# Moved loads, weights in two arrays, and eight low planes made by GpSimd

## The chip, the cores and the metric

The kernel runs on the 8 cores of one Trainium2 chip. Each core computes 512 of the 4096 output rows; the cores exchange nothing. The metric is the device time of the slowest core in microseconds (us). TensorE is called PE, VectorE DVE, ScalarE ACT, GpSimd POOL; SP is the queue from which every DMA of this kernel is issued.

## The reference

For x of 4096 x 512 and an adjacency matrix of 4096 x 4096:

```python
h = relu(layernorm(x))
q = h @ W_q.T + b_q;  k = h @ W_k.T + b_k;  v = h @ W_v.T + b_v
z = (q @ k.T) / sqrt(512) * adj
z = where(z == 0, -10000, z)
out = x + relu(softmax(z, axis=1) @ v)
```

## The kernel before

The kernel never forms q and k. It first makes M = W_q.T W_k (with terms for the biases), then G = M h.T for the core's own 512 rows, and the scores are G against the turned h of all rows. Likewise the softmax weights P multiply h itself, and W_v is applied once at the end. All large products run in float16 pairs: a number is split into a high plane (cast to float16) and a low plane (what the cast left), and each product is three matmuls (high-high, low-high, high-low).

**Tiles and units.** The 4096 rows are 32 tiles of 128 rows, loaded four at a time: `load_x(g)` brings tiles 4g to 4g+3 (1 MB). Eight tiles are a group. A unit n (0 to 15) is one group (n // 4) against one block of 128 own rows (n % 4). For each unit there are two half scores on PE (`score(n, 0)`, `score(n, 1)`, 12 matmuls each, L467), an evacuation and masking on DVE (`evacuate` L815, `find_bias` L823 to L837), `exp` and `high_p` on ACT (L644, L655), `low_p` on DVE (L842), a transpose of the two planes of P by DMA (`turn_p`, L327), and `weigh(n)` on PE (24 matmuls, L480), whose result `add_o` adds up on DVE. `load_adj(n)` brings the unit's 512 KB of adjacency into one of four buffers (L301).

**Planes of h.** For a tile t, `row_stats` and `moments` on DVE give mean and variance; the inverse root is found by three Newton steps on POOL (`roots(b)` for four tiles, L401 to L409). `rectify` and `high_h` on ACT make the high plane, `low_h` the low plane. For t below `POOL_LOW_FROM` (16) DVE makes the low plane (L788), ACT rectifies as soon as the mean is known (L610) and scales in `high_h` (L620). From 16 on, POOL makes it (L413), and ACT applies mean and scale together (L613, then the cast L622) once the roots are done. `turn_h(t)` transposes the planes of tiles t and t+1 by DMA into `h_turned` (L318). The scores of unit 4 need tiles 8 to 11 (`score(4, 0)`) and tiles 12 to 15 (`score(4, 1)`).

**What sets the order.** Each engine's program is written out by hand, and engines wait for each other by semaphores. SP issues all loads and transposes in one written order; where it waits for a plane, all that stands behind waits too. On PE, after the six half scores of units 0 to 3 that follow `turn_h(6)`, come `weigh(0)`, `weigh(1)`, `score(4, 0)`, `weigh(2)`, `score(4, 1)`, and from unit 5 on both halves of a score and then the weighing of the unit two before.

**The end.** On DVE, unit 15 runs `evacuate(15, 1)`, `find_bias(15)`, `add_o(12)`, `add_sum(14)`, `low_p(15)`, and then `add_o(13)`, `low_o(0)`. PE's `turn_o(0)` (L494) waits for `add_o(12)`, and `turn_o(1)` for `low_o(0)`.

Of the kernel before, what the change touches and what calls it, by code (L numbers as in the profile page):

```python
# [49 lines left out]
W_COLS = 2 * DIM + 2  # L50
# [11 lines left out]
POOL_LOW_FROM = 16  # L62
# [3 lines left out]
def adj_preln_attention(nc, x, adj_t, w_rows, wv_t, bv, out):  # L66
    ctx = ExitStack()
    with ctx:
# [210 lines left out]
        def _(sp):  # L279
# [103 lines left out]
        def _(pool):  # L383
# [31 lines left out]
            for b in range(1, 6):  # L415
                roots(b)
# [171 lines left out]
        def _(act):  # L588
            sc = nc.scalar

            def square(i, w, j, e):
# [142 lines left out]
        def _(dve):  # L734
# [350 lines left out]
```

## Time and profile before

| | us |
|---|---|
| median of 3 runs (233.13 to 234.43) | 233.88 |
| the profiled execution's own time | 233.43 |
| its span, slowest core (core 5) | 231.6 |
| spans of the 8 cores | 227.0 to 231.6 |
| PE busy, of the span | 219.3 (95%) |
| DVE busy | 157.1 (68%) |
| ACT busy | 106.2 (46%) |
| POOL busy | 48.3 (21%) |

The page is that of the slowest core; the other cores run the same program on other data, and can be read in the same views. The time is 1.8 us more than the span of the slowest core (233.43 against 231.6). A timeline row gives start, duration, engine, line, output and inputs, the number of instructions merged, and in brackets how long the engine sat idle before and what ended that. PEclk is the granted share of PE's clock.

### The profile page before, as it was taken

To read this page: it belongs to the slowest core of one execution; us is meant where nothing else is said; L and a number is where in the kernel's file an instruction comes from. 1 tells how busy PE (TensorE), PEld (TensorE's weight loads), DVE (VectorE), ACT (ScalarE), POOL (GpSimd) and SP (SyncE) were. 2 spreads that over 40 slices of the span, in tenths; PEclk is the share of its full clock that TensorE was granted. 3 is DMA by queue.
4 is the path that set the end of the run, shared out by engine and by line. 5 is a ranking of instruction groups with operands and counts; after the bars stand their busy time and mean duration, and the time that the engine had idled before them with its cause. 6 is when DMAs were issued, how large, how long until landed. Compare 5 with 4: busy or idle time off the path is not lost.

```text
span 231.6 us, 3068 instructions; the slowest of 8 cores (227.0 to 231.6 us)
## 1 busy us (share of the span) xinstructions
PE 219.3 (95%) x1038; PEld 107.0 (46%) x1038; DVE 157.1 (68%) x338; ACT 106.2 (46%) x182; POOL 48.3 (21%) x115
## 2 busy tenths in 40 slices
PE   8999799989959999999999999999999999799993
PEld 7323374744424444444444444444444444345672
DVE  0289846969989598689885864636485964653533
ACT  2439639258749305849353719264452404231000
POOL 1000030050080017927733084130000000000000
PEclk9999979999988999999999999999999999999999
DMA  4899985779999994199987998949177075331211
GB/s 118 237 378 282 181 248 192 147 176 325 279 204 269 208 183 118 37 238 159 281 193 141 241 238 184 227 90 200 22 161 171 10 120 184 61 65 28 91 43 47
DMA packets 72287, 39.26 MB, mean 169 GB/s; under 512 B 67152, under 2 KB 67408, under 8 KB 71120
## 3 DMA queue, kind: packets, MB, share of 16 engines
q1 hardware_dynamic: 72272, 39.07, 74.4%
q8 instruction: 8, 0.13, 0.2%
q14 instruction: 7, 0.06, 0.1%
HBM read 21.24 MB, written 1.05 MB: 96 GB/s over the span
## 4 chain that ended last, share of the span: by engine, by line
PE 71%; DMA 12%; DVE 9%; ACT 3%; SPq 2%; issue 1%; ACTq 0%
PE o_bank L480 34%; PE z_bank L467 28%; DMA h_turned<-h_all 5%; DMA h_all<-x 4%; PE z_bank L506 4%; DMA pT<-p_pair 4%; DVE h_all L788 2%; DVE s_buf L829 2%; PE o_bank L449 2%; PE z_bank L480 1%; SPq L318 1%; DVE stats L745 1%; DVE mask L823 1%; DVE s_buf L815 1%; PE ht_bank L449 1%
## 5 line engine op out<-in xcount | busy, mean ns | idle before, releaser
L480 PE MATMUL o_bank<-h_all,pT 128*128 128x512 f16 (+1 forms) x384 | 84.6, 378 | 2.8 <-DMA pT<-p_pair 2.8
L467 PE MATMUL z_bank<-h_turned,g_pair 128*128 128x512 f16 x384 | 85.8, 379 | 0.8 <-DMA h_turned<-h_all 0.8
L480 PEld LDWEIGHTS o_bank<-h_all,pT 128*128 128x128 f16 x384 | 37.9, 99 | 46.6 <-DMA pT<-p_pair 3.3
L467 PEld LDWEIGHTS z_bank<-h_turned,g_pair 128*128 128x128 f16 x384 | 37.1, 98 | 47.1 <-issue 2.4
L644 ACT ACTIVATE s_buf<-s_buf,exp_bias,kappa 128x1024 f32<-128x1024 f32 x16 | 19.9, 1241 | 61.8 <-DVE neg_exp_bias L837 61.8
L815 DVE SCALAR_TENSOR_TENSOR s_buf<-z_bank,q_bias,adj_buf 128x512 f32<-128x512 f32 x32 | 23.6, 747 | 23.6 <-PE z_bank L467 23.5
L842 DVE TENSOR_TENSOR p_pair<-s_buf,p_pair 128x1024 f16<-128x1024 f32 x16 | 19.7, 1230 | 11.2 <-ACT p_pair L655 11.1
L413 POOL TENSOR_TENSOR h_all<-r_buf,h_all 128x512 f16<-128x512 f32 x16 | 20.7, 1305 | 29.6 <-ACT h_all L622 29.4
L745 DVE BATCH_NORM_STATS2 stats<-h_all 128x6 f32<-128x512 f32 x32 | 20.5, 681 | 2.2 <-DMA h_all<-x 2.1
L401 POOL TENSOR_TENSOR newton<-rstd 128x4 f32<-128x4 f32 x21 | 6.3, 298 | 71.6 <-DVE rstd L738 70.5
L613 ACT ACTIVATE r_buf<-h_all,shift,rstd 128x512 f32<-128x512 f32 x16 | 12.9, 809 | 11.5 <-POOL shift L409 11.5
L829 DVE CUSTOM_DVE_ANT_0 s_buf<-s_buf,mask,z_max 128x1024 f32<-128x1024 f32 x12 | 17.0, 1414 | 0.4
L655 ACT CAST p_pair<-s_buf 128x1024 f16<-128x1024 f32 x16 | 16.7, 1046 | 0.5
L430 PE MATMUL z_bank<-h_turned 128*128 128x512 f32 x32 | 15.5, 612 | 0.9 <-DMA h_turned<-w_rows 0.9
L823 DVE TENSOR_SCALAR mask<-s_buf,masked_z 128x1024 f32<-128x1024 f32 x16 | 12.7, 792 | 0.5
L622 ACT CAST h_all<-r_buf 128x512 f16<-128x512 f32 x16 | 9.9, 619 | 1.4
L856 DVE SCALAR_TENSOR_TENSOR o_sum<-o_sum,fade,o_bank 128x512 f32<-128x512 f32 (+1 forms) x12 | 8.6, 718 | 2.7 <-PE o_bank L480 2.7
L610 ACT ACTIVATE r_buf<-h_all,neg_mean 128x512 f32<-128x512 f32 x12 | 8.3, 712 | 4.7 <-DVE neg_mean L754 4.7
L430 PEld LDWEIGHTS z_bank<-h_turned 128*128 128x128 f32 x32 | 5.6, 189 | 10.3 <-issue 8.2
L506 PE MATMUL z_bank<-wv_pair,o_pair 128*128 128x512 f16 (+1 forms) x48 | 9.9, 352 | 0.3 <-issue 0.3
L662 ACT ACTIVATE o_pair<-ht_bank 128x512 f16<-128x512 f32 (+1 forms) x4 | 2.2, 539 | 16.3 <-PE ht_bank L494 16.3
L620 ACT ACTIVATE h_all<-r_buf,rstd 128x512 f16<-128x512 f32 x12 | 8.3, 717 | 2.5 <-POOL shift L409 1.9
(110 smaller groups left out, 182.5 us busy)
## 6 DMA issues: line engine op xcount, KB each, us to landing
adj_buf<-adj_t SPq DMA_DIRECT2D x16, 512.0 KB, 4.8
h_all<-x SPq DMA_DIRECT2D x7, 1024.0 KB, 12.8
h_turned<-w_rows SPq DMA_DIRECT2D x1, 1026.0 KB, 12.9
h_all<-x SPq DMA_DIRECT2D x2, 512.0 KB, 10.5
wv_all<-wv_t SPq DMA_DIRECT2D x1, 1024.0 KB, 7.0
wv_all<-x SPq DMA_DIRECT2D x1, 1024.0 KB, 5.6
out<-wv_all SPq DMA_DIRECT2D x3, 256.0 KB, 2.5
h_turned<-w_rows SPq DMA_DIRECT2D x1, 513.0 KB, 7.6
```

Source lines behind the costliest of these rows:

```text
L413: gp.tensor_tensor(h_pair[:, t, LO, :], r_of(t), h_pair[:, t, HI, :], ALU.subtract).then_inc(pool_lo_ready, 1)
L430: mm = pe.matmul(m_bank[d][:, :], wq_all[:, e, d * P:(d + 1) * P], wk_all[:, e, :], start=(e == 0), stop=(e == KC - 1))
L467: mm = pe.matmul(tile_runs(z_bank[i % Z_BANKS][:, :]), g_pair[:, b, k, c * P:(c + 1) * P], hT[:, k_group % 2, half, :, a, k, :], start=(k ...
L480: mm = pe.matmul(bank[:, cols], pT[n % 2][:, b, j, :], h_pair[:, GROUP_TILES * k_group + j, a, cols], start=(j == 0 and m == 0), stop=(j = ...
L506: mm = pe.matmul(y_bank[n][:, cols], o_pair[c % 2][:, a, k, :], wv_pair[:, b, k, cols], start=(k == 0 and m == 0), stop=(k == KC - 1 and m ...
L644: sc.activation(s_buf[n % S_BUFS][:, :], s_buf[n % S_BUFS][:, :], ACT.Exp, bias=exp_bias[:, n:n + 1], scale=kappa[:, 0:1], accum_out=p_sum ...
L655: sc.copy(p_pair[n % 2][:, 0, :], s_buf[n % S_BUFS][:, :]).then_inc(p_hi_ready, 1)
L745: v.bn_stats(stats[:, t, :], h_all[:, t, :]).then_inc(stats_ready, 1)
L815: v.scalar_tensor_tensor(out=s_buf[n % S_BUFS][:, cols], in0=z_bank[i % Z_BANKS][:, :], scalar=q_bias[:, n % QT:n % QT + 1], in1=adj_buf[n ...
L823: v.tensor_scalar(mask[:, :], s_buf[n % S_BUFS][:, :], 0.0, masked_z[:, 0:1], ALU.is_equal, ALU.mult).then_inc(mask_ready, 1)
L829: v.tensor_tensor_reduce(out=s, in0=s, in1=mask[:, :], scale=1.0, scalar=LOWEST if n < QT else z_max[:, n - QT:n - QT + 1], op0=ALU.add, o ...
L842: v.tensor_tensor(p_pair[n % 2][:, 1, :], s_buf[n % S_BUFS][:, :], p_pair[n % 2][:, 0, :], ALU.subtract).then_inc(p_lo_ready, 1)
```

## The change

- **Loads.** `load_x(2)` and `load_adj(0)` stand behind `turn_h(0)` and `turn_h(2)` in SP's order, where they stood ahead. Ahead of `turn_p(0)` there now stand `load_adj(2)`, `load_adj(3)` and `load_x(4)`, where there stood `load_adj(2)`, `load_x(5)` to `load_x(7)` and `load_adj(3)`. `load_x(5)` comes behind `turn_p(1)`, `load_adj(5)` moves behind `turn_h(10)`, `load_x(6)` goes into unit 4 and `load_x(7)` into unit 5.
- **Weights.** One array of 1026 columns becomes two of 513 (W_k with b_q, W_q with b_k), each loaded by its own DMA; partition p takes row e * 128 + p where it took row 4p + e.
- **Low planes.** `POOL_LOW_FROM` is 8. POOL makes the low planes of tiles 8 to 15, between `roots(2)`, `roots(3)` and `roots(4)`, and ACT's `rectify` of these tiles waits for the roots. DVE has eight `low_h` fewer.
- **The end.** In unit 15 `add_o(12)` stands ahead of `find_bias(15)`.

SP's order from the load of tiles 12 to 15 (the first row) on, before; `h_turned<-h_all` are the transposes of h, `pT<-p_pair` those of P, `h_all<-x` loads of four tiles each, and the number behind adj_buf is the buffer, so 0 and 1 are units 4 and 5:

```order
L301 DMA adj_buf2<-adj_t 128x1024
L296 DMA h_all<-x 128x2048 x3
L301 DMA adj_buf3<-adj_t 128x1024
L327 DMA_TRANSPOSE pT0<-p_pair0 128x16x128
L301 DMA adj_buf0<-adj_t 128x1024
L327 DMA_TRANSPOSE pT1<-p_pair1 128x16x128
L301 DMA adj_buf1<-adj_t 128x1024
L318 DMA_TRANSPOSE h_turned<-h_all 128x16x128 x2
L327 DMA_TRANSPOSE pT0<-p_pair0 128x16x128
L318 DMA_TRANSPOSE h_turned<-h_all 128x16x128 x2
```

And the same stretch of the changed kernel:

```order
L295 DMA adj_buf2<-adj_t 128x1024
L295 DMA adj_buf3<-adj_t 128x1024
L290 DMA h_all<-x 128x2048
L321 DMA_TRANSPOSE pT0<-p_pair0 128x16x128
L295 DMA adj_buf0<-adj_t 128x1024
L321 DMA_TRANSPOSE pT1<-p_pair1 128x16x128
L290 DMA h_all<-x 128x2048
L312 DMA_TRANSPOSE h_turned<-h_all 128x16x128 x2
L295 DMA adj_buf1<-adj_t 128x1024
L321 DMA_TRANSPOSE pT0<-p_pair0 128x16x128
L312 DMA_TRANSPOSE h_turned<-h_all 128x16x128 x2
```

Ahead of the first transpose of P stand one load of x and two of adjacency where there were three and two. Between the second one and the transposes of tiles 8 to 11 stands a load of x where there was one of adjacency, and that one now stands ahead of the third transpose of P.

DVE's order in unit 15 before, from the second evacuation on (`o_sum` with `o_bank0` is `add_o(12)`, `p_pair1` is `low_p(15)`, `o_bank1` is `add_o(13)`, `o_pair0` is `low_o(0)`):

```order
L815 SCALAR_TENSOR_TENSOR s_buf1<-z_bank1,q_bias,adj_buf3 128x512
L823 TENSOR_SCALAR mask<-s_buf1,masked_z 128x1024
L829 ISA s_buf1,z_max<-s_buf1,mask,z_max 128x1024
L829 ISA z_max 128x1
L835 TENSOR_SCALAR exp_bias<-z_max,neg_kappa 128x1
L837 TENSOR_SCALAR neg_exp_bias<-z_max,kappa 128x1
L856 SCALAR_TENSOR_TENSOR o_sum<-o_sum,fade,o_bank0 128x512
L865 SCALAR_TENSOR_TENSOR run_sum<-run_sum,fade,p_sum 128x1
L842 TENSOR_TENSOR p_pair1<-s_buf1,p_pair1 128x1024
L856 SCALAR_TENSOR_TENSOR o_sum<-o_sum,fade,o_bank1 128x512
L872 SCALAR_TENSOR_TENSOR o_pair0<-ht_bank,o_pair0 128x512
```

And in the changed kernel:

```order
L814 SCALAR_TENSOR_TENSOR s_buf1<-z_bank1,q_bias,adj_buf3 128x512
L855 SCALAR_TENSOR_TENSOR o_sum<-o_sum,fade,o_bank0 128x512
L822 TENSOR_SCALAR mask<-s_buf1,masked_z 128x1024
L828 ISA s_buf1,z_max<-s_buf1,mask,z_max 128x1024
L828 ISA z_max 128x1
L834 TENSOR_SCALAR exp_bias<-z_max,neg_kappa 128x1
L836 TENSOR_SCALAR neg_exp_bias<-z_max,kappa 128x1
L864 SCALAR_TENSOR_TENSOR run_sum<-run_sum,fade,p_sum 128x1
L841 TENSOR_TENSOR p_pair1<-s_buf1,p_pair1 128x1024
L855 SCALAR_TENSOR_TENSOR o_sum<-o_sum,fade,o_bank1 128x512
L871 SCALAR_TENSOR_TENSOR o_pair0<-ht_bank,o_pair0 128x512
```

One addition moved up by five instructions; the mask, the maximum and all behind them stand one instruction later.

The diff at its core:

```diff
-W_COLS = 2 * DIM + 2
+W_COLS = DIM + 1
-POOL_LOW_FROM = 16
+POOL_LOW_FROM = 8
...
             def load_w(i):
                 es = W_PARTS[i]
-                sp.dma_start(w_all[:, es, :], w_rows[:, es, :]).then_inc(w_loaded[i], 16)
-
-            def load_first_w():
-                for cols in (slice(0, DIM), slice(DIM, W_COLS)):
-                    sp.dma_start(w_all[:, 0, cols], w_rows[:, 0, cols]).then_inc(w_loaded[0], 16)
+                for w, rows in enumerate((wk_rows, wq_rows)):
+                    sp.dma_start(w_all[:, es, w, :], rows.rearrange("(e p) d -> p e d", p=P)[:, es, :]).then_inc(w_loaded[i], 16)
...
-            for b in range(1, 6):
+            for b in range(1, 3):
+                roots(b)
+            for t in range(8, 12):
+                low_h(t)
+            roots(3)
+            for t in range(12, 16):
+                low_h(t)
+            for b in range(4, 6):
                 roots(b)
             for t in range(16, 24):
                 low_h(t)
...
                     for t in TURN_IN.get(n, ()):
                         turn_h(t)
+                if n in (QT, QT + 1):
+                    load_x(n + 2)
...
                 evacuate(n, 1)
+                if n == UNITS - 1:
+                    add_o(n - 3)
                 find_bias(n)
-                add_o(n - 3)
+                if n < UNITS - 1:
+                    add_o(n - 3)
```

## Rows read from the trace of the kernel before

**Rows 1.** The page: busy time, share of the span and instructions by engine
```profile
PE 219.3 (95%) x1038; PEld 107.0 (46%) x1038; DVE 157.1 (68%) x338; ACT 106.2 (46%) x182; POOL 48.3 (21%) x115
```

**Rows 2.** The cores: span, mean granted clock
```profile
core 1: 231.4 us, clock 0.993
core 5: 231.6 us, clock 0.984
core 7: 227.0 us, clock 0.998
```

**Rows 3.** Timeline of core 1, PE: start, us, line, tiles, count, [idle before, releaser]
```profile
30.78 1.46 PE L449 MATMUL o_bank<-h_turned,o_sum 128*128 128x256 f16 x6 [0.93 <-DVE o_sum L793]
...
49.45 15.71 PE L467 MATMUL z_bank<-h_turned,g_pair 128*128 128x512 f16 x72 [0.76 <-DMA h_turned<-h_all]
66.63 10.53 PE L480 MATMUL o_bank<-h_all,pT 128*128 128x512 f16 x48 [1.47 <-DMA pT<-p_pair]
78.30 2.75 PE L467 MATMUL z_bank<-h_turned,g_pair 128*128 128x512 f16 x12 [1.14 <-DMA h_turned<-h_all]
```

**Rows 4.** Chain of core 1: start, us, what
```profile
81.05 5.18 PE o_bank L480 x24
86.23 7.77 PE z_bank L467 x36
```

**Rows 5.** Chain of core 5: start, us, what
```profile
47.91 2.78 PE z_bank L467 x12
...
86.44 7.77 PE z_bank L467 x36
```

**Rows 6.** Timeline of core 5, PE
```profile
29.01 1.31 PE L449 MATMUL o_bank<-h_turned,o_sum 128*128 128x256 f16 x9 [1.55 <-DMA h_turned<-h_all]
...
66.45 12.22 PE L480 MATMUL o_bank<-h_all,pT 128*128 128x512 f16 x48 [2.83 <-DMA pT<-p_pair]
```

**Rows 7.** SP's queue of core 1, at the first transpose of P
```profile
59.74 4.90 SPq L327 DMA_TRANSPOSE pT<-p_pair  x1
```

**Rows 8.** The page: packets in all; issues by tile, KB, us to landing
```profile
DMA packets 72287, 39.26 MB, mean 169 GB/s; under 512 B 67152, under 2 KB 67408, under 8 KB 71120
adj_buf<-adj_t SPq DMA_DIRECT2D x16, 512.0 KB, 4.8
...
wv_all<-x SPq DMA_DIRECT2D x1, 1024.0 KB, 5.6
...
pT<-p_pair SPq DMA_TRANSPOSE x16, 4.5
```

**Rows 9.** DMA of core 5 from 73 to 82 us, transposes only
```profile
DMA packets 7749, 1.95 MB, mean 217 GB/s; under 512 B 7749, under 2 KB 7749, under 8 KB 7749
```

**Rows 10.** Stretches of core 5: us, busy by engine, granted clock, DMA share, GB/s
```profile
48.60:62.00 13.40, 13.40 (x64) 6.06 (x63) 11.42 (x20) 10.15 (x15) 2.04 (x10) 1.00 0.94 290
29.00:33.40 4.40, 4.39 (x25) 3.17 (x26) 2.65 (x7) 1.55 (x3) 2.04 (x11) 0.61 0.78 229
66.40:78.70 12.30, 12.25 (x49) 5.24 (x50) 11.70 (x21) 10.02 (x14) 2.70 (x7) 0.86 1.13 242
```

**Rows 11.** Timeline of core 5, DVE: the mask of two units
```profile
54.58 0.75 DVE L823 TENSOR_SCALAR mask<-s_buf,masked_z 128x1024 f32<-128x1024 f32 x1
...
97.48 1.33 DVE L823 TENSOR_SCALAR mask<-s_buf,masked_z 128x1024 f32<-128x1024 f32 x1
```

**Rows 12.** POOL's low planes by line: ns min/median/max, first and last start
```profile
L413 POOL TENSOR_TENSOR h_all<-r_buf,h_all x16: 1147/1158/2139, 93.9 to 154.8; 128x512 f16<-128x512 f32 x16
```

**Rows 13.** Timeline of core 5, the end
```profile
201.36 0.74 DVE L856 SCALAR_TENSOR_TENSOR o_sum<-o_sum,fade,o_bank 128x512 f32<-128x512 f32 x1
202.16 0.66 PE L494 MATMUL ht_bank<-ident,o_sum 128*128 128x128 f32 x4 [1.40 <-DVE o_sum L856]
206.10 0.68 DVE L872 SCALAR_TENSOR_TENSOR o_pair<-ht_bank,o_pair 128x512 f16<-128x512 f32 x1
207.83 0.60 PE L494 MATMUL ht_bank<-ident,o_sum 128*128 128x128 f32 x4
```

More of the change, by code:

```diff
@@ L138, in adj_preln_attention @@
         hT = h_turned[:, 0:2 * H_TURNED].rearrange("p (b h t s k n) -> p b h t s k n", b=2, h=2, t=QUAD, s=2, k=KC)
-        w_all = h_turned[:, H_TURNED:H_TURNED + 2 * KC * W_COLS].bitcast(F32).rearrange("p (k n) -> p k n", k=KC)
-        wk_all, wq_all = w_all[:, :, 0:DIM], w_all[:, :, DIM:2 * DIM]
-        b_cols = [w_all[:, :, 2 * DIM + j] for j in range(2)]
+        w_all = h_turned[:, H_TURNED:H_TURNED + 4 * KC * W_COLS].bitcast(F32).rearrange("p (k w n) -> p k w n", k=KC, w=2)
+        wk_all, wq_all = w_all[:, :, 0, 0:DIM], w_all[:, :, 1, 0:DIM]
+        b_cols = [w_all[:, :, j, DIM] for j in range(2)]
         m_pair = o_sum[:, :, :].rearrange("p t n -> p (t n)").bitcast(F16).rearrange("p (s k n) -> p s k n", s=2, k=KC)
@@ L329, in turn_p @@
                                        ).then_inc(p_moved[n % 2], 16)
-            load_first_w()
+            load_w(0)
             load_w(1)
@@ L336, in _ @@
             load_x(1)
+            turn_h(0)
+            turn_h(2)
             load_adj(0)
             load_x(2)
-            turn_h(0)
-            turn_h(2)
+            load_adj(1)
             load_x(3)
-            load_adj(1)
-            load_x(4)
             turn_h(4)
@@ L346, in _ @@
             load_adj(2)
-            load_x(5)
-            load_x(6)
-            load_x(7)
             load_adj(3)
+            load_x(4)
             turn_p(0)
@@ L353, in _ @@
             turn_p(1)
-            load_adj(5)
+            load_x(5)
             turn_h(8)
             turn_h(10)
+            load_adj(5)
             turn_p(2)
@@ L591, in square @@
             def square(i, w, j, e):
-                act.wait_ge(w_loaded[w_part(e)], w_sum(e))
+                act.wait_ge(w_loaded[w_part(e)], 32)
                 if i >= 4:
@@ L776, in add_u @@
             def add_u(e):
-                dve.wait_ge(w_loaded[w_part(e)], w_sum(e))
+                dve.wait_ge(w_loaded[w_part(e)], 32)
                 if e == 0:
@@ L982, in _ @@
             low_p(0)
-            low_h(8)
             row_stats(12)
@@ L991, in _ @@
             find_bias(2)
-            for t in range(9, 12):
-                low_h(t)
             low_p(2)
@@ L1064 @@
     x, adj = given["x"], given["adj"]
-    w_rows = _np.concatenate([given["L0_gnn_W_k"], given["L0_gnn_W_q"], given["L0_gnn_b_q"][:, None],
-                              given["L0_gnn_b_k"][:, None]], axis=1).reshape(P, KC, W_COLS)
-    shared = {"w_rows": w_rows, "wv_t": given["L0_gnn_W_v"].T, "bv": given["L0_gnn_b_v"]}
+    shared = {"wk_rows": _np.concatenate([given["L0_gnn_W_k"], given["L0_gnn_b_q"][:, None]], axis=1),
+              "wq_rows": _np.concatenate([given["L0_gnn_W_q"], given["L0_gnn_b_k"][:, None]], axis=1), "wv_t": given["L0_gnn_W_v"].T, "bv": given["L0_gnn_b_v"]}
     shared = {name: _np.ascontiguousarray(a) for name, a in shared.items()}
```

16 lines of the change are left out of this document (4 added, 12 removed).

## The prediction

> **What bounds the kernel now.** The busy shares come first: PE is busy 95% of the slowest core's span [rows 1], so only the time in which PE waits or runs at a lower clock can be won, and no less work is given to it. Next the cores, because the metric is the slowest: cores 1 and 5 end within 0.2 us of each other at 231.4 and 231.6, core 7 at 227.0 [rows 2]. What helps core 5 alone moves the time by 0.2. So I work the sum on core 1 and check it on core 5.
>
> The PE timeline of core 1 shows where it waits [rows 3]: 0.76 for the turned h of tiles 4 to 7 (49.45), 1.47 for `turn_p(0)` (66.63), 1.14 for `turn_h(10)` (78.30). From `score(4, 1)` on, at 86.23 in its chain [rows 4], I found no further wait until the end's 1.40, shown here on core 5 [rows 13]. So a core's time is the start of `score(4, 1)` plus a constant: 231.4 - 86.2 = 145.2 on core 1 and 231.6 - 86.4 = 145.2 on core 5 [rows 2, 4, 5]. The question is what the change does to that start, and to the end.
>
> **Where the stretch ends last.** From `turn_p(0)` on the DMA queue works its transfers off in the order of issue: `turn_p(0)`, adjacency 4, `turn_p(1)`, adjacency 5, `turn_h(8)`, `turn_h(10)`, `turn_p(2)`, `turn_h(12)`, `turn_h(14)`. PE waits for the first and for `turn_h(10)`. Their prices:
> - A transpose. 67,152 small packets in 32 transposes are 2,098 each [rows 8]; 7,749 of them pass in 9 us when only transposes run [rows 9], 861 per us. 2,098 / 861 = 2.44 us each.
> - An adjacency load among them. On core 1, 78.30 - 66.63 = 11.67 us pass between the landings of `turn_p(0)` and `turn_h(10)` [rows 3], for three transposes and two loads: (11.67 - 3 x 2.44) / 2 = 2.2 us each.
> - A load of x instead. By landing times a lone 1 MB load takes 0.8 us more than a 512 KB one (5.6 against 4.8 [rows 8]); at the 290 GB/s that the queue moves when full of loads [rows 10] the other 0.52 MB take 1.8. I take 1.4 more, near the middle, and keep 0.8 and 1.8.
>
> **The loads, step by step, on core 1.**
> 1. Before, 4 MB stand between `turn_h(6)` and `turn_p(0)`, at 290 GB/s some 14 us; `turn_p(0)` is issued at 59.74 [rows 7] and lands at 66.63, 6.9 us later, where the median is 4.5 [rows 8]. Now 2 MB stand there, 7 us, and are through before it is issued. It lands at 59.74 + 4.5 = 64.2, and with 0.6 for POOL (below) at 64.8. PE is ready at 49.45 + 15.71 = 65.16 [rows 3]. The 1.47 are gone, and with them core 5's 2.83 [rows 6].
> 2. What is late next is `turn_h(10)`. It has the same work ahead, with x5 in place of adjacency 5: 64.8 + 11.67 + 1.4 = 77.9. PE is ready at 65.16 + 10.53 = 75.7, and waits 2.2 us where it waited 1.14. `score(4, 0)` starts 0.4 earlier than before.
> 3. Adjacency 5 is now ahead of `turn_p(2)`: 77.9 + 2.2 + 2.44 = 82.55. PE has ended `score(4, 0)` at 77.9 + 2.75 = 80.65 and waits 1.9 us, a new wait. Before, `turn_p(2)` came 2.44 behind `turn_h(10)`, inside that score.
> 4. `weigh(2)` takes 5.18 [rows 4], so `score(4, 1)` starts at 87.7. `turn_h(12)` and `turn_h(14)` land at 82.55 + 2 x 2.44 = 87.4, just covered. Before it was 86.23: **core 1 loses 1.5 us.**
>
> Core 5 by the same steps, from 47.91 in place of 49.45 [rows 5], comes to 86.2 against 86.44: it gains 0.2, since its own stall had been longer. The stall's removal is real, but x5 and adjacency 5 give it back within three transposes. x6 and x7 go behind `turn_p(3)` and `turn_h(18)`. With x7 (2.2 + 1.4 = 3.6 us) unit 5 has 2.44 + 2.2 + 4.88 + 3.6 = 13.1 us of transfers beside 2 x 5.18 = 10.4 of PE work. I price it at nothing, because each P is made almost a unit ahead of its weighing; without that cover `weigh(5)` would wait 2.7 us.
>
> **The early loads.** x2 and adjacency 0 no longer stand before `turn_h(0)`. Core 5 waits 1.55 us for that transpose at 29.01, but core 1 waits at 30.78 for DVE's low plane of M [rows 3, 6]. So up to 1.5 us on core 5, and nothing on core 1. I take zero. The moved loads are needed only when the first scores are evacuated, behind G.
>
> **The weights.** The same bytes in two more DMAs. No row shows what splitting costs; the nearest is that twice the bytes land 0.8 us later [rows 8], so I bound it by -0.8 (whole rows in a block may also win) and +0.8, and take 0: the bytes do not change.
>
> **POOL in place of DVE.** Eight low planes at 1.16 (median) to 2.14 us [rows 12] are 9.3 to 17 us on an engine that is busy 48.3 of 231.6. Two effects. DVE loses 8 x 0.7 us of work, at places where it then waits for ACT or PE, so nothing is won. And DVE's own work slows beside POOL: the mask takes 0.75 alone and 1.33 with a POOL low plane beside it [rows 11]. The low planes of tiles 8 and 9 now run while units 0 and 1 are masked, ahead of `turn_p(0)`: one such meeting is the 0.6 above; none and two bound it by 0 and 1.2. The Trainium skill (SBUF — State Buffer, "Who interferes with whom") says that the port pair shared by the two engines is an exclusive lock, so that the second to start blocks until the first is through. The masks of rows 11 agree; by that rule two meetings with a whole POOL operation would cost up to 2.3, and the sum would be 1.7 us higher.
>
> **The end.** `add_o(12)` is ahead of `find_bias(15)`, so PE's 1.40 us wait goes [rows 13]. But `find_bias(15)`, `exp`, `low_p(15)`, `add_o(13)` and `low_o(0)` follow one addition (0.75) later: `low_o(0)` ends at 206.10 + 0.68 + 0.75 = 207.5, and `turn_o(1)`, at 207.83 before, waits for it. **Gain 0.3**, not 1.4; both are bounds.
>
> **The sum.** Core 1: +1.5 - 0.3 = +1.2, ends at 232.6. Core 5: -0.5. The slowest core goes from 231.6 to 232.6, +1.0. Against the profiled execution's own 233.43 that is 234.4; its time lies 0.45 below the median of 233.88, which would give 234.9. I take 234.6.
>
> **The rivals.**
> - *The queue keeps up.* If the transfers are through before PE needs them, `score(4, 1)` starts at 65.16 + 10.53 + 2.75 + 5.18 = 83.6 on core 1, 2.6 earlier. With the end 2.9, so 228.5, and the slowest core wins 3.1: 230.6. For it: 1 MB less lies ahead of `turn_h(14)` in all. Against it: the queue stands empty before `turn_p(0)`, and that time is not made up.
> - *The clock falls in the new waits* (slower). Core 5 waited 2.83 us before `weigh(0)`; then the granted clock averaged 0.86 over 66.4 to 78.7 [rows 10] (1.2 in place of 2.4 GHz for part of it) and the two weighings took 12.22 against 10.53 on core 1 [rows 3, 6], 1.7 us. Core 1's waits of 1.47 and 1.14 were followed by none. The new ones, 2.2 and 1.9 close together, lie between. If it falls during `weigh(2)` on a slow core, 236.3. It decides once those two waits together act like core 5's one.
> - *The front gets shorter.* An earlier `turn_h(0)` lets PE start sooner; on core 5 the clock stood at 0.61 over 29.0 to 33.4 [rows 10], which is 1.7 us lost, and core 7 with a mean of 0.998 had none of it [rows 2]. If the slow cores lose this fall: 232.9. Against it: core 1 is bound by DVE there.
> - *POOL comes late.* `roots(3)` waits behind the low planes of 8 to 11, and tiles 12 to 15 behind it. Their planes must be there when `turn_h(14)` has its turn, at 85 us; I have them near 78 to 80. Only a delay of over 5 us shows; then about 237.
>
> **How the numbers follow.** Forecast 0.45, its own range 233.0 to 236.0; queue keeps up 0.18; clock 0.18; front 0.12; POOL late 0.05; the rest 0.02. About 0.5% (1.2 us) is what a measurement can tell: below 232.7 is faster, above 235.05 slower. Faster: 0.17 + 0.03 (forecast) + 0.06 (front) = 0.26. Slower: 0.17 + 0.15 + 0.05 = 0.37. Same: 0.37. The range is 230.4 to 236.8, the ends of the first two rivals with little beyond.
>
> **What would show it.** Right: no wait before `weigh(0)`, about 2 us before `score(4, 0)` and before `weigh(2)`, `score(4, 1)` at 87 to 88 on core 1; in the end a wait of about 1 at `turn_o(1)` and none at `turn_o(0)`. Wrong in the queue's prices: `score(4, 1)` below 85 on all cores. Wrong in the front: `score(0, 1)`, at 49.45 and 47.91 before, earlier by over 1 us on the slow cores. Wrong on the clock: `weigh(1)` and `weigh(2)` above 5.2 us each.

## The result

The changed kernel takes 236.80 us (median of 4, 235.88 to 237.34) where the kernel before took 234.14 in the same comparison: ratio 1.0128 (0.95 interval 1.0096 to 1.016), slower by 1.3%. Forecast were 234.6 us and, at 0.37 each, no change or slower. Executions in which the chip was in its slower state (up to 270 us) are left out of all ratios and means. The profiled execution took 236.27 us, with a span of 234.5 on the slowest core, now core 6. Its cores:

```profile
core 1: 232.6 us, clock 0.993
...
core 3: 233.2 us, clock 0.978
...
core 5: 233.3 us, clock 0.978
core 6: 234.5 us, clock 0.977
```

Against [rows 2] core 1 lost 1.2 us and core 5 lost 1.7; core 6, at 229.8 before, lost 4.7. The mean over the eight cores went from 229.7 to 231.9, in one execution each. Busy time and the groups concerned, on the page of core 6 (a group: busy us, mean ns, then idle us before it and its releaser):

```profile
PE 221.3 (94%) x1038; PEld 107.3 (46%) x1038; DVE 154.2 (66%) x330; ACT 106.2 (45%) x182; POOL 56.9 (24%) x123
...
L468 PE MATMUL z_bank<-h_turned,g_pair 128*128 128x512 f16 x384 | 87.3, 384 | 3.1 <-DMA h_turned<-h_all 3.1
L481 PE MATMUL o_bank<-h_all,pT 128*128 128x512 f16 (+1 forms) x384 | 83.1, 372 | 0.7 <-DMA pT<-p_pair 0.6
...
L822 DVE TENSOR_SCALAR mask<-s_buf,masked_z 128x1024 f32<-128x1024 f32 x16 | 13.6, 853 | 0.5
L431 PE MATMUL z_bank<-h_turned 128*128 128x512 f32 x32 | 16.7, 651 | 2.6 <-DMA h_turned<-wq_rows 2.6
```

POOL is busy 8.6 more than in [rows 1] for eight low planes more, and DVE has eight instructions fewer. The float32 products of L431 now wait 2.6 for weights, the scores 3.1 for the turned h. PE's busy time is 2.0 above [rows 1], which is the page of another core, with the same 1038 matmuls: that is time at a lower clock.

Core 1 first, since the sum was worked on it; PE's timeline, to be read beside [rows 3, 4]:

```profile
30.28 0.49 PE L450 MATMUL o_bank<-h_turned,o_sum 128*128 128x256 f16 x3 [0.93 <-DVE o_sum L792]
...
49.47 15.71 PE L468 MATMUL z_bank<-h_turned,g_pair 128*128 128x512 f16 x72 [1.08 <-DMA h_turned<-h_all]
65.13 10.53 PE L481 MATMUL o_bank<-h_all,pT 128*128 128x512 f16 x48
77.82 2.75 PE L468 MATMUL z_bank<-h_turned,g_pair 128*128 128x512 f16 x12 [2.15 <-DMA h_turned<-h_all]
82.46 5.35 PE L481 MATMUL o_bank<-h_all,pT 128*128 128x512 f16 x24 [1.89 <-DMA pT<-p_pair]
88.16 7.93 PE L468 MATMUL z_bank<-h_turned,g_pair 128*128 128x512 f16 x36 [0.35 <-DMA h_turned<-h_all]
...
202.25 0.60 PE L495 MATMUL ht_bank<-ident,o_sum 128*128 128x128 f32 x4
202.69 5.34 PE L481 MATMUL o_bank<-h_all,pT 128*128 128x512 f16 x24
208.74 0.63 PE L495 MATMUL ht_bank<-ident,o_sum 128*128 128x128 f32 x4 [0.70 <-DVE o_pair L871]
```

No wait before `weigh(0)` at 65.13, 2.15 before `score(4, 0)`, 1.89 before `weigh(2)`; at the end none at `turn_o(0)` and 0.70 at `turn_o(1)`. Core 5, the other core of the sum, looks otherwise:

```profile
78.30 5.28 PE L468 MATMUL z_bank<-h_turned,g_pair 128*128 128x512 f16 x12 [4.06 <-DMA h_turned<-h_all]
83.37 5.38 PE L481 MATMUL o_bank<-h_all,pT 128*128 128x512 f16 x24
88.59 7.93 PE L468 MATMUL z_bank<-h_turned,g_pair 128*128 128x512 f16 x36
```

It waits 4.06 before `score(4, 0)`, and `score(4, 1)` starts at 88.59. Now core 6, before (line numbers one lower):

```profile
16.25 1.13 PE L430 MATMUL z_bank<-h_turned 128*128 128x512 f32 x2 [0.36 <-DMA h_turned<-w_rows]
17.31 1.02 PE L438 MATMUL ht_bank<-h_turned 128*1 128x512 f32 x2
18.26 2.84 PE L430 MATMUL z_bank<-h_turned 128*128 128x512 f32 x6
21.03 1.02 PE L438 MATMUL ht_bank<-h_turned 128*1 128x512 f32 x2
...
48.13 15.71 PE L467 MATMUL z_bank<-h_turned,g_pair 128*128 128x512 f16 x72 [0.68 <-DMA h_turned<-h_all]
65.37 10.55 PE L480 MATMUL o_bank<-h_all,pT 128*128 128x512 f16 x48 [1.53 <-DMA pT<-p_pair]
76.78 2.75 PE L467 MATMUL z_bank<-h_turned,g_pair 128*128 128x512 f16 x12 [0.86 <-DMA h_turned<-h_all]
79.37 5.34 PE L480 MATMUL o_bank<-h_all,pT 128*128 128x512 f16 x24
84.55 7.93 PE L467 MATMUL z_bank<-h_turned,g_pair 128*128 128x512 f16 x36
```

and after:

```profile
17.56 1.12 PE L431 MATMUL z_bank<-h_turned 128*128 128x512 f32 x2 [2.40 <-DMA h_turned<-wq_rows]
18.62 1.50 PE L439 MATMUL ht_bank<-h_turned 128*1 128x512 f32 x2
20.04 4.01 PE L431 MATMUL z_bank<-h_turned 128*128 128x512 f32 x6
23.99 1.02 PE L439 MATMUL ht_bank<-h_turned 128*1 128x512 f32 x2
...
50.91 15.71 PE L468 MATMUL z_bank<-h_turned,g_pair 128*128 128x512 f16 x72 [0.66 <-DMA h_turned<-h_all]
66.51 5.35 PE L481 MATMUL o_bank<-h_all,pT 128*128 128x512 f16 x24
72.49 5.35 PE L481 MATMUL o_bank<-h_all,pT 128*128 128x512 f16 x24 [0.63 <-DMA pT<-p_pair]
80.27 4.44 PE L468 MATMUL z_bank<-h_turned,g_pair 128*128 128x512 f16 x12 [2.42 <-DMA h_turned<-h_all]
84.79 5.35 PE L481 MATMUL o_bank<-h_all,pT 128*128 128x512 f16 x24
89.98 7.93 PE L468 MATMUL z_bank<-h_turned,g_pair 128*128 128x512 f16 x36
```

The 4.7 us of core 6 fall in three places.
- **Weights: +2.8** (`score(0, 1)` from 48.13 to 50.91). The third part of the weights comes 1.3 later. Behind this wait of 2.40 the clock falls to its lower level: six matmuls take 4.01 in place of 2.84, and the stretch from 17.56 to 23.99 is 1.65 longer than the same work before.
- **Loads: +2.65** (36.42 to 39.07 us from there to `score(4, 1)`). The wait of 1.53 before `weigh(0)` is gone. In its place come 0.63 before `weigh(1)` and 1.56 more before `score(4, 0)`; and behind that wait the clock falls again: 12 matmuls take 4.44 in place of 2.75. These 1.7 us stand where PE would otherwise wait: `turn_p(2)` lands at 84.74, and `weigh(2)` starts at 84.79. On core 1, where the clock did not fall, PE waited 1.89 at this place.
- **End: -0.7** (from `score(4, 1)` to the end 144.5 in place of 145.25).

The granted clock of core 6 in the two stretches (us, busy by engine, granted clock, DMA share, GB/s); before, the first stood at 1.00:

```profile
16.50:24.00 7.50, 6.44 (x11) 1.96 (x12) 6.46 (x15) 5.92 (x16) 0.00 (x0) 0.77 0.62 157
...
79.00:85.00 6.00, 4.65 (x13) 1.61 (x14) 2.79 (x7) 3.00 (x4) 2.60 (x2) 0.72 1.02 228
```

Over all cores: the wait for the third part of the weights had a mean of 0.6 us (at most 1.3) and has one of 1.5 (at most 2.4). The waits before `score(4, 0)` are 2.0 to 2.4 on six cores, 3.41 on core 4 and 4.06 on core 5. Between 74 and 81 us the clock fell on no core before, and now on seven of eight, all but core 1. The falls at `score(4, 0)` cost nearly nothing: `weigh(2)` starts 0.05 us behind the landing of `turn_p(2)` on seven cores and 0.56 behind it on core 5. Near 19 us the clock falls on cores 3 and 6, which are among the three slowest, and there nothing hides it.

### The profile page after: what moved, and what is told of

The parts are those of the page before. It is cut to its first block, busy times and chain, and to the rows that moved or that the text cites. A ratio compares the mean times of both kernels' runs of the same rounds, so it can differ in the third digit from the quotient of the medians.

```text
span 234.5 us, 3070 instructions; the slowest of 8 cores (229.8 to 234.5 us)
## 1 busy us (share of the span) xinstructions
PE 221.3 (94%) x1038; PEld 107.3 (46%) x1038; DVE 154.2 (66%) x330; ACT 106.2 (45%) x182; POOL 56.9 (24%) x123
## 3 DMA queue, kind: packets, MB, share of 16 engines
q1 hardware_dynamic: 72816, 39.07, 70.3%
## 4 chain that ended last, share of the span: by engine, by line
PE 66%; DVE 14%; DMA 10%; issue 4%; ACT 3%; SPq 2%; DVEq 0%; ACTq 0%
PE o_bank L481 27%; PE z_bank L468 27%; DMA h_turned<-wq_rows 6%; PE z_bank L507 4%; PE z_bank L431 3%; DVE s_buf L828 3%; DMA pT<-p_pair 3%; DVE mask L822 2%; DMA h_turned<-h_all 2%; DVE s_buf L814 2%; ACT p_pair L654 1%; PE o_bank L450 1%; PE z_bank L481 1%; DVE stats L744 1%; PE ht_bank L439 1%
## 5 line engine op out<-in xcount | busy, mean ns | idle before, releaser
L468 PE MATMUL z_bank<-h_turned,g_pair 128*128 128x512 f16 x384 | 87.3, 384 | 3.1 <-DMA h_turned<-h_all 3.1
L481 PE MATMUL o_bank<-h_all,pT 128*128 128x512 f16 (+1 forms) x384 | 83.1, 372 | 0.7 <-DMA pT<-p_pair 0.6
L481 PEld LDWEIGHTS o_bank<-h_all,pT 128*128 128x128 f16 x384 | 37.3, 98 | 43.6 <-DMA pT<-p_pair 2.1
L407 POOL TENSOR_TENSOR h_all<-r_buf,h_all 128x512 f16<-128x512 f32 x24 | 30.4, 1273 | 41.7 <-ACT h_all L621 41.5
L612 ACT ACTIVATE r_buf<-h_all,shift,rstd 128x512 f32<-128x512 f32 x24 | 19.4, 809 | 12.8 <-POOL shift L403 12.8
L431 PE MATMUL z_bank<-h_turned 128*128 128x512 f32 x32 | 16.7, 651 | 2.6 <-DMA h_turned<-wq_rows 2.6
L395 POOL TENSOR_TENSOR newton<-rstd 128x4 f32<-128x4 f32 x21 | 5.3, 253 | 54.6 <-DVE rstd L737 53.5
L621 ACT CAST h_all<-r_buf 128x512 f16<-128x512 f32 x24 | 14.8, 618 | 2.1
L822 DVE TENSOR_SCALAR mask<-s_buf,masked_z 128x1024 f32<-128x1024 f32 x16 | 13.6, 853 | 0.5
L431 PEld LDWEIGHTS z_bank<-h_turned 128*128 128x128 f32 x32 | 6.1, 206 | 13.0 <-issue 9.4
L399 POOL TENSOR_SCALAR newton<-newton 128x4 f32<-128x4 f32 x21 | 8.1, 388 | 1.8
L450 PE MATMUL o_bank<-h_turned,o_sum 128*128 128x256 f16 x48 | 6.7, 289 | 1.3 <-DVE o_sum L792 1.1
```

The lines of the kernel that those rows point to most:

```text
L407: gp.tensor_tensor(h_pair[:, t, LO, :], r_of(t), h_pair[:, t, HI, :], ALU.subtract).then_inc(pool_lo_ready, 1)
L431: mm = pe.matmul(m_bank[d][:, :], wq_all[:, e, d * P:(d + 1) * P], wk_all[:, e, :], start=(e == 0), stop=(e == KC - 1))
L468: mm = pe.matmul(tile_runs(z_bank[i % Z_BANKS][:, :]), g_pair[:, b, k, c * P:(c + 1) * P], hT[:, k_group % 2, half, :, a, k, :], start=(k ...
L481: mm = pe.matmul(bank[:, cols], pT[n % 2][:, b, j, :], h_pair[:, GROUP_TILES * k_group + j, a, cols], start=(j == 0 and m == 0), stop=(j = ...
L612: sc.activation(r_of(t), h_all[:, t, :], ACT.Relu, bias=shift[:, t:t + 1], scale=rstd[:, t:t + 1]).then_inc(r_ready, 1)
```

## The experiments

Ratios are to the kernel before, run on the same chip within the same job, with the 0.95 interval. "Mean" is the change of the mean span over all eight cores and executions, in us, which is finer than the slowest core; its standard error is 0.1 to 0.3. The jobs ran on four chips, and on them the mean span of the kernel before is itself 231.0, 230.9, 229.7 and 231.0, so a difference of two runs from different chips can be off by as much as that.

The traces give a second measure: the stretch from `score(0, 1)` to `score(4, 1)`, mean of the eight cores of one execution each. It is 36.7 us in the kernel before, and 36.0 to 37.4 in the four other runs with its order and low planes; 38.8 and 38.3 in two traces of the changed kernel.

**The four parts alone.** Each edit is one bullet of the change, on the kernel before; they ran on one chip.

The weights in two arrays, six DMAs in place of four, and nothing else:

> The kernel before with the weights in two arrays of 513 columns, and nothing else changed. Theory A (the weights carry the loss on the slowest cores: in the changed kernel PE waited 2.6 us for wq_rows on core 6, 2.8 on core 1, where before it waited 1.2): the slowest core starts score(0, 1) 1 to 3 us later than before and the time is 1 to 2.5 us above before, ratio 1.005 to 1.011. Theory B (the loss is the load order and the clock alone): ratio 0.998 to 1.002.

Measured: 1.0049 (1.0011 to 1.0086), mean +0.57, the slowest core +1.4. The third part is waited for 1.0 to 3.3 us, and the clock falls behind that wait on cores 3, 5 and 6.

SP's new order of loads alone (the head of the edit; the rest is that of the change):

```diff
             load_x(1)
-            load_adj(0)
-            load_x(2)
             turn_h(0)
             turn_h(2)
+            load_adj(0)
+            load_x(2)
...
```

> The kernel before with SP's new order of loads alone. Theory A (x5 ahead of turn_h(8) and the clock falling in the wait before score(4, 0)): the wait before weigh(0) is gone, PE waits 2 to 3.5 us before score(4, 0), the clock falls there on most cores, and the time is 0 to 1.5 us above before, ratio 1.000 to 1.006. Theory B (the order is harmless, the loss is elsewhere): ratio 0.99 to 0.998.

Measured: 1.0049 (1.0017 to 1.0081), mean +0.88. PE on core 1 and then on core 5:

```profile
77.38 4.44 PE L467 MATMUL z_bank<-h_turned,g_pair 128*128 128x512 f16 x12 [2.48 <-DMA h_turned<-h_all]
...
74.31 2.75 PE L467 MATMUL z_bank<-h_turned,g_pair 128*128 128x512 f16 x12 [1.97 <-DMA h_turned<-h_all]
78.82 5.35 PE L480 MATMUL o_bank<-h_all,pT 128*128 128x512 f16 x24 [1.76 <-DMA pT<-p_pair]
```

Two patterns: either the clock falls behind the first wait, and the slowed score covers the second one; or it does not, and PE waits a second time, 1.76. Both take about the same, 1.7 to 1.8, and in both `weigh(2)` starts 0.05 us behind the landing of `turn_p(2)`, on all cores. So the fall takes the place of the second wait and costs nothing of its own; the lateness of that transpose is the cost. The stall at `weigh(0)` was gone on all cores; the stretch takes 38.4.

The low planes of tiles 8 to 15 on POOL, and nothing else:

```diff
-POOL_LOW_FROM = 16
+POOL_LOW_FROM = 8
...
```

> The kernel before with the low planes of tiles 8 to 15 made by GpSimd, and nothing else changed. Theory A (it delays the first transpose of P a little by slower masks, which the queue of loads ahead of it hides): ratio 0.998 to 1.003. Theory B (the shared port makes DVE late all over the stretch): turn_p(0) is issued over 1.5 us later, ratio 1.005 or more.

Measured: 1.0049 (1.0006 to 1.0092), mean +0.42. DVE masks unit 0 and unit 1 on core 4:

```profile
51.65 0.75 DVE L828 TENSOR_SCALAR mask<-s_buf,masked_z 128x1024 f32<-128x1024 f32 x1
...
54.74 1.70 DVE L828 TENSOR_SCALAR mask<-s_buf,masked_z 128x1024 f32<-128x1024 f32 x1
```

The second mask meets a POOL low plane and takes 0.95 us more (0.86 to 0.95 on all cores); `weigh(0)` on this core waits 2.78, where it waited 1.43 in the kernel before, and the 48 matmuls of the two weighings take 12.22.

The end alone:

```diff
+                if n == UNITS - 1:
+                    add_o(n - 3)
                 find_bias(n)
-                add_o(n - 3)
+                if n < UNITS - 1:
+                    add_o(n - 3)
```

> The kernel before with add_o(12) ahead of find_bias(15), and nothing else changed. Theory A (the chain through low_p(15) and low_o(0) is 0.75 us later and PE waits for it at turn_o(1)): gain 0.3 to 0.7 us, ratio 0.997 to 0.999. Theory B (the whole wait of 1.4 us is won): ratio 0.994.

Measured: 0.9979 (0.9937 to 1.0021), mean -0.56. The median alone does not tell it from nothing; the mean does.

The four ratios add up to +1.26%, against 1.28% for the whole. In the mean, the finer measure, they add up to +1.31 us, and the whole costs 2.1 (next run).

**The whole again, and without the weights.** The changed kernel once more, on another chip:

> The changed kernel again, on the chip and in the rounds of the three below. Theory A (weights, loads and low planes each cost 0.5%): ratio to before 1.009 to 1.015; the wait before score(4, 0) is 2 to 4 us and the clock falls behind it on five cores or more. Theory B (the first comparison caught before in its fastest runs): 1.005 or less.

Measured: 1.0146 (1.0111 to 1.0181), mean +2.06. The waits before `score(4, 0)` are 1.75 to 2.6 on all cores; the clock falls there on five, and near 18.5 us on three.

The changed kernel with the old weight array and its DMAs:

> The changed kernel with the weights in one array as before. Theory A (the parts add: weights alone cost 0.5%, loads 0.5, low planes 0.5, the end -0.2): ratio to before 1.005 to 1.010, and no wait over 1.5 us for the third part of the weights. Theory B (with the loads reordered the weights' lateness is hidden, as x2 and adjacency 0 no longer queue behind them): ratio as the changed kernel, 1.013.

Measured: 1.0032 (0.9997 to 1.0067), mean +0.87: below the whole by 1.2 in the mean. Loads, POOL and end alone give 0.88 + 0.42 - 0.56 = 0.74, so nothing large sits between these three. The weights seem to cost more on top of them (1.2) than alone (0.57), but the two runs behind the 1.2 are from different chips, and their mean spans themselves, 231.7 and 231.8, are equal. Some 0.7 of the 2.1 is not shown to belong to any part.

**What in the weights costs.** The old array, each part in two DMAs by columns (as the first part had been):

```diff
-                sp.dma_start(w_all[:, es, :], w_rows[:, es, :]).then_inc(w_loaded[i], 16)
+                for cols in (slice(0, DIM), slice(DIM, W_COLS)):
+                    sp.dma_start(w_all[:, es, cols], w_rows[:, es, cols]).then_inc(w_loaded[i], 16)
```

> The kernel before, its one weight array kept, with each of the three weight loads in two DMAs by columns, as the first is already. Theory A (the number of DMAs or the size of their pieces, 2 KB in place of 4 and 8, is what makes the weights late): as with two arrays, PE waits 1.8 us or more for the third part in the mean of the cores, and the mean span is 0.4 to 0.8 us above before. Theory B (the place of the rows in memory): as before, a wait of about 1 us and no change.

Measured: 1.0052 (1.0028 to 1.0076), mean +0.74. PE on core 6:

```profile
16.98 1.12 PE L431 MATMUL z_bank<-h_turned 128*128 128x512 f32 x2 [2.23 <-DMA h_turned<-w_rows]
```

And the placement, partition p taking row e * 128 + p, with as many DMAs as before. By it the third part comes in pieces of 4 KB where they were 8, since a partition's two rows no longer lie side by side:

```diff
+            w_blocks = w_rows.rearrange("(e p) d -> p e d", p=P)
-                sp.dma_start(w_all[:, es, :], w_rows[:, es, :]).then_inc(w_loaded[i], 16)
+                sp.dma_start(w_all[:, es, :], w_blocks[:, es, :]).then_inc(w_loaded[i], 16)
...
```

> The kernel before with one weight array and as many DMAs as before, but partition p takes row e * 128 + p, as in the change. Theory A (number or size of pieces): like before but for the third part, whose pieces are 4 KB where they were 8; mean span 0 to 0.3 us above before. Theory B (the place of the rows): a wait of 1.8 us or more for the third part, mean span 0.4 to 0.8 us above.

Measured: 1.0017 (0.9991 to 1.0043), mean -0.06. The mean wait for the third part is 2.2 us with the split, 1.0 with the placement and 0.6 in the kernel before. Placement and pieces of 4 KB together cost nothing that shows in the time. The cost is in the pieces of 2 KB, or in the two DMAs more; these two were not told apart.

**Where x5 and the adjacencies should stand.** The changed kernel, with x5 ahead of `turn_p(0)` and adjacency 5 back behind `turn_p(1)`:

```diff
             load_x(4)
+            load_x(5)
             turn_p(0)
             load_adj(4)
             turn_p(1)
-            load_x(5)
+            load_adj(5)
             turn_h(8)
             turn_h(10)
-            load_adj(5)
             turn_p(2)
```

> The changed kernel with load_x(5) ahead of turn_p(0) and load_adj(5) back between turn_p(1) and turn_h(8); nothing else changed. Theory A (x5 ahead of turn_h(8) and adjacency 5 ahead of turn_p(2) are what PE waits for, and the clock falls there): the wait before score(4, 0) drops from 2.1 to 4.1 us to 1 to 1.7, that before weigh(2) is gone, the clock falls there on few cores, and the mean span of the cores is 1.5 to 2.5 us below that of the changed kernel (ratio to before 1.000 to 1.005). Theory B (these waits come from the low planes being late): the waits stay, ratio 1.013.

Measured: 0.9969 (0.9931 to 1.0008), mean -0.95, where the changed kernel has +2.06. PE on core 5:

```profile
77.72 2.75 PE L468 MATMUL z_bank<-h_turned,g_pair 128*128 128x512 f16 x12 [1.63 <-DMA h_turned<-h_all]
80.31 5.34 PE L481 MATMUL o_bank<-h_all,pT 128*128 128x512 f16 x24
```

The wait before `weigh(2)` is gone on all cores, that before `score(4, 0)` is 0.3 to 2.0, and the clock falls near 77 us on one core; the stretch takes 36.0. The two means are from different chips. On the chip of this run stood the changed kernel with the old weights: its mean is 1.8 above, though it lacks the cost of the weights (0.6 alone), and its stretch takes 39.1. So the placement of two loads was worth some 2.4 to 3 us; it is what the change lost in the middle.

Two orders that go further, on the kernel before, with its weights and DVE's low planes and the new end. Both adjacencies stand ahead of `turn_p(0)`; x2, adjacency 0, x4, x6 and x7 stand as in the change:

```diff
...
-            load_x(5)
-            load_x(6)
-            load_x(7)
             load_adj(3)
-            turn_p(0)
+            load_x(4)
             load_adj(4)
-            turn_p(1)
             load_adj(5)
+            turn_p(0)
+            turn_p(1)
+            load_x(5)
             turn_h(8)
...
```

> A version meant to be faster: the kernel before with the end's new order and the loads in a third order. As in the change, x2 and adjacency 0 stand behind turn_h(2); behind turn_h(6) stand adjacency 2, 3, x4, adjacency 4, 5, then turn_p(0), turn_p(1), x5, turn_h(8). Adjacency 4 and 5 so use the time in which the queue is empty. By the prices (2.44 per transpose, 3.6 per x) turn_h(10) lands 2.44 x 4 + 3.6 = 13.4 us behind the start of turn_p(0)'s transfer, about when PE is ready, and there is no wait over 1 us: 2 to 3 us below before on every core, ratio 0.987 to 0.992. If the low planes of DVE are what is late next, the wait before score(4, 1) is 1 to 2 us and the ratio 0.993 to 0.997.

Measured: 0.9884 (0.9836 to 0.9932), median 232.46, mean -2.46, as expected; but waits of 0.8 to 1.5 before `score(4, 0)` are left. The other one keeps the early loads where they were and has x4 ahead of `turn_h(4)` and x5 in x4's place:

> As early_adj, but with the early loads as before (adjacency 0 and x2 ahead of turn_h(0), x4 ahead of turn_h(4)), and x5 in x4's place behind turn_h(6): no load but the adjacencies is left between turn_p(0) and unit 4. No wait for the queue before score(4, 1): 2 to 3 us below before. Against early_adj it tells what the early move is worth: if turn_h(0) landing sooner helps, early_adj starts score(0, 1) 0.5 to 1 us earlier in the mean of the cores and its clock falls near 30 us on fewer.

Measured: 0.9902 (0.9869 to 0.9935), mean -1.98. `score(0, 1)` starts 0.6 us later than with the early move, in the mean of the cores of one trace each, and the stretch behind it takes 35.4 in both. So the early move seems worth about half a us, at the limit of what two such means can tell. The first order repeated on another chip:

> early_adj again, on the chip and in the rounds of its two neighbours, since its first interval was wide (6 runs). Ratio to before 0.986 to 0.993. Should it come out at 0.996, as early_adj_pool did on another chip, the low planes on GpSimd cost nothing and the two chips differ in what the loads win.

Measured: 0.9883 (0.9857 to 0.9909), 232.35, mean -2.67. PE on core 1:

```profile
61.41 10.52 PE L480 MATMUL o_bank<-h_all,pT 128*128 128x512 f16 x48
73.29 2.75 PE L467 MATMUL z_bank<-h_turned,g_pair 128*128 128x512 f16 x12 [1.35 <-DMA h_turned<-h_all]
75.87 5.34 PE L480 MATMUL o_bank<-h_all,pT 128*128 128x512 f16 x24
```

One wait of 1.35 is all that is left between the scores of unit 0 and `score(4, 1)`.

The same with POOL's low planes, and x5 behind `turn_h(10)`:

> early_adj with the low planes of tiles 8 to 15 made by GpSimd, and x5 behind turn_h(10) in place of ahead of turn_h(8). Theory A (the low planes of DVE still make turn_h(10) late, PE waited 0.8 to 1.5 us before score(4, 0) in early_adj): that wait falls under 0.5 us and the mean span is up to 1 us lower than early_adj's 228.4. Theory B (what pool_only showed, 0.4 us more in the mean from slower masks and roots behind low planes, holds here too): the mean span is 0.3 us or more above early_adj's.

Measured: 0.9963 (0.9939 to 0.9988), mean -1.08, where the order had -2.46 and -2.67. That difference is not shown to be a loss: on this chip the kernel before is itself 1.2 us shorter, and the mean spans of the order are 228.4 and 228.3 with DVE's low planes and 228.7 with POOL's; the stretch takes 35.4 and 35.8 against 35.8. The order with DVE's planes was not run on this chip. `score(4, 0)` no longer waits, since x5 is out of its way; the wait has moved on to `weigh(2)`, where core 5 waits 2.09 for `turn_p(2)` and core 1 for DVE's addition:

```profile
75.57 2.75 PE L474 MATMUL z_bank<-h_turned,g_pair 128*128 128x512 f16 x12
79.01 5.34 PE L487 MATMUL o_bank<-h_all,pT 128*128 128x512 f16 x24 [0.68 <-DVE o_sum L857]
```

Whether POOL's low planes cost anything with these loads stays open; since x5 moved too, a cost would not be POOL's alone.

**Is it the wait that lowers the clock?** The changed kernel, with eight matmuls of no use ahead of the wait before `score(4, 0)`:

```diff
+                if (n, half) == (QT, 0):
+                    for _ in range(FILLERS):
+                        pe.matmul(tile_runs(ht_bank[:, :]), g_pair[:, 0, 0, 0:P], hT[:, 0, 0, :, 0, 0, :], start=True, stop=True)
```

> The changed kernel with eight more matmuls of 512 columns (1.7 us at 216 ns each), whose results nobody reads, on PE ahead of the wait of score(4, 0). Theory A (the clock falls because PE waits there, and that fall is a part of the loss): score(4, 0) starts when it did, the fall near 77 us is gone on most cores, and the mean span is 0.5 to 1.2 us below the changed kernel's (2.1 above before), ratio to before 1.007 to 1.012. Theory B (the clock falls whatever PE does): falls near 77 us on five cores or more, ratio 1.013 to 1.015.

Measured: 1.0203 (1.0165 to 1.0242), mean +3.87: slower, where 0.5 to 1.2 us of gain had been expected. PE on core 0:

```profile
77.77 1.89 PE L465 MATMUL ht_bank<-h_turned,g_pair 128*128 128x512 f16 x8
79.92 2.77 PE L472 MATMUL z_bank<-h_turned,g_pair 128*128 128x512 f16 x12 [0.25 <-DMA h_turned<-h_all]
86.03 7.04 PE L485 MATMUL o_bank<-h_all,pT 128*128 128x512 f16 x24 [3.35 <-DMA pT<-p_pair]
```

The first half of the theory holds: with PE fed, the score runs in 2.76 or 2.77 on all cores, even on the two that still waited behind the useless matmuls (2.20 and 1.83). But `turn_p(2)` then landed 6.1 us behind `turn_h(10)`, against 4.4 to 4.7 over the cores of the changed kernel, PE waited 3.2 to 3.6 on all cores, and the clock fell behind that wait instead, 24 matmuls in 6.75 to 8.30 where they take 5.34. Why that transpose came 1.5 us later stays open; SP had issued it at the same distance. The gain that had been expected could not have come in any case: in the changed kernel `weigh(2)` starts with the landing of `turn_p(2)`, so a faster score only makes PE wait longer.

The same question at another place: four small matmuls of zeros in the 0.93 us wait near 30 us, on the best order (they are recorded as eight):

```diff
                 for k in ks:
+                    if (half, c, k) == (0, 0, 1):
+                        for _ in range(4):
+                            pe.matmul(ht_bank[:, 0:P], zeros[:, :], zeros[:, :], start=True, stop=True)
```

> early_adj with four more small matmuls on PE in the wait for the second low plane of M near 29 us. Theory A (the fall of the clock near 30 us, on about half the cores, follows from that wait): fewer cores fall there, each 1.7 us faster; the mean span is 0.3 to 0.8 us below early_again's. Theory B (the fall there follows from the whole stretch before, the f32 products and the single-column matmuls): no change.

Measured: 0.9877 (0.9844 to 0.991), 232.39, mean -3.06 against -2.67 without. PE on core 1:

```profile
28.50 1.06 PE L447 MATMUL ht_bank<-zeros 128*128 128x128 f32 x8
29.59 0.49 PE L452 MATMUL o_bank<-h_turned,o_sum 128*128 128x256 f16 x3
```

No core shows the fall near 30 us. The same order without the four matmuls has it on five cores in its first trace and on two in its second, the kernel before on six. In the median nothing is gained over the order alone, in the mean 0.4 with a standard error of 0.3, so a gain in time is not shown.

The best version is the order with both adjacencies early, which is 1.2% faster than before with or without the four matmuls.

## Why the prediction was wrong

**The steps that failed.** The first is the term for the weights, which the sum put at nothing: the third part is 1.3 us late on core 6, the clock falls behind that wait, and core 6 loses 2.8 us by both. The second are the queue's prices, which hold on core 1 and were carried to the others: five transfers priced at 13.1 us took 13.7 to 14.9 on cores 4, 5 and 6. Core 6, the slowest, lost 2.8 us to the weights and 2.65 to the loads and gained 0.7 at the end, where the sum had 0, 1.5 and 0.3.

**What came as worked out, on core 1.** `turn_h(10)` at 77.82 (77.9 forecast), `turn_p(2)` at 82.46 (82.55), waits of 2.15 and 1.89 (2.2 and 1.9), no wait before `weigh(0)`. `score(4, 1)` came at 88.16 instead of 87.7, since `turn_h(14)`, "just covered", was late by 0.35. The core ends at 232.6, as forecast. Part of this is luck. `turn_p(0)` landed at 65.1 in place of 64.8, just when PE was ready, and the five transfers behind it took 12.6 us in place of 13.1, so two errors cancel. Singly the prices are rougher than their sum: x5 lands 4.2 behind the transfer before it (3.6 forecast), the adjacency 2.2 (2.2), the transposes 1.9 to 2.2 (2.44). And the end gained 0.9 in place of 0.3, while `score(4, 1)` came 0.5 later than forecast. x6 and x7 cost nothing: beside 0.63 before `weigh(1)`, L481 waits for no transpose on the page's core.

**Core 5 did not follow the same steps.** They gave `score(4, 1)` at 86.2, a gain of 0.2. It came at 88.59, 2.3 later than before: the five transfers took 14.9 us where core 1's took 12.6, PE waited 4.06, and the 12 matmuls behind took 5.28, which ended 0.5 after `turn_p(2)` had landed. On core 4 they took 13.9, and PE waited 3.41. Why the queue is slower there stays open.

**Weights: "the bytes do not change".** This step took 0 out of bounds of +-0.8. It costs 0.5% alone, +0.6 in the mean and +1.4 on the slowest core. The wait for the third part grew by 0.9 us in the mean and by 2.0 on core 6, over the bound. The bounds also lacked what can follow the wait: behind the two longest, 2.36 and 2.40 on cores 3 and 6, the clock fell amid the float32 products, another 1.65 on core 6. The nearest row, landing times of loads of different sizes, says nothing of more and smaller pieces at the same bytes.

**The clock, a rival at 0.18.** Its fall came, on seven of eight cores, but not its price. It stood at `score(4, 0)`, right behind the first wait and not in `weigh(2)`, and its 1.7 us took the place of the second wait of 1.9; `weigh(1)` and `weigh(2)` kept their 5.35. That the measured time lies near the rival's 236.3 is luck. Where a fall did cost was not on the list: amid the float32 products near 19 us. The comparison by which the rival was set low failed too: the rows of core 1 had shown waits of 1.47 and 1.14 with no fall, core 5's one wait of 2.83 one, and 2.2 was put "between". Core 1 is the one core that did not fall, but that is chance: in the second trace of the changed kernel core 1 falls, and cores 0, 4 and 5 do not.

**POOL: 0.6 for slower masks.** One meeting was right, its price was not: the mask of unit 1 takes 0.86 to 1.0 more on all cores, not 0.58, and `turn_p(0)` is issued 0.85 later behind `score(0, 1)` on core 1. In [rows 11] POOL's operation had been under way for a third of its time when the mask began; here both begin within 0.1 us. Alone the edit costs +0.42 in the mean and 0.5% in the median. The Trainium skill (SBUF — State Buffer, "Who interferes with whom"), by which the second of the two engines blocks until the first is through, fits: in [rows 11] and on all cores of the changed kernel the mask ends 0.55 us behind the end of POOL's operation. The meetings on the path were one, not the two that gave 2.3.

**The early loads, taken at zero.** In the changed kernel no core waits for `turn_h(0)` near 29 us, where five had waited 1.2 to 1.8 for it; they wait 0.93 for DVE there. The two orders above put this at about half a us of gain. On cores 3 and 6 the late weights hide it.

**The end: 0.3 of bounds 0.3 and 1.4.** Measured are 0.56 in the mean, and 0.9 on core 1 and 0.7 on core 6 from `score(4, 1)` to the end. `low_o(0)` was taken to be late by a whole addition. On core 1 it starts 8.04 us behind the last evacuation where it started 7.90, in part since `add_o(13)` had waited 0.29 for PE before and waits no longer; so the low end was too cautious.

**One core for the slowest.** The sum was made on core 1 and carried to core 5, then the slowest. But the lateness of the weights and the falls of the clock differ from core to core, and the time is that of whichever has most of them: here core 6, fourth of eight before. In the four executions of the changed kernel the slowest is core 6, 4, 0 and 2. Core 6 lost 2.8 us to the weights, where all cores lose 0.6 in the mean.

One argument of the prediction was also wrong in its count: 2 MB less, x6 and x7, lie ahead of `turn_h(14)`, not 1 MB. The sum does not use it.

## What to carry to other kernels

In one queue that works off transposes and loads in the order of issue, put a load that nobody waits for soon where the queue would stand empty, not between two transposes that TensorE waits for: moving two loads was worth some 2.4 to 3 us here. A new wait of TensorE amid matmuls may bring a fall of the clock, on some cores and not on others; what it costs depends on what TensorE waits for next, since a fall ahead of another wait only fills that wait. So look at every core, and at the landing behind the slowed work. Equal bytes in more and smaller pieces are not an equal load where the first work of the kernel waits for it. And compare a variant with the old kernel on the same chip: here two chips differ by 1.2 us on the same program.

## What was not expected of the hardware

- Of the six waits of 2.0 to 2.4 us before `score(4, 0)` in the changed kernel, five were followed by a fall and one (core 1, 2.15) was not; where it fell, 12 matmuls took 4.25 to 4.44 in place of 2.75, and the rest ran at full speed again. In the second trace of the changed kernel waits of 2.03 to 2.61 were followed by a fall on five cores, and waits of 1.75, 2.01 and 2.21 were not, so the length of the wait alone does not decide.
- With weight loads split by columns PE waits 2.2 us in the mean for the third part, with whole ones of the same bytes 0.6, and 1.0 with the other placement of rows; the placement made no difference to the time (-0.06 in the mean).
- Filling a wait of TensorE kept the clock up both times, on all eight cores, but once the transpose behind it landed 1.5 us later, on all cores; why stays open.
- A mask on DVE that meets a low plane on POOL ends 0.55 us behind POOL's operation, wherever in it the mask began: 1.33 us for a mask that met part of one, 1.61 to 1.75 for one that met the whole, 0.75 alone.
